# Moving a projection half and the bank assignment in the fused attention and routing stage

### What is the reference?

```python
# first layer, for each block b of 8
xn  = layernorm(x)
q   = xn  @ q_w + q_b                 # 16 heads of 32
k   = ctx @ k_w + k_b                 # only the first 100 rows of ctx are seen (causal mask)
v   = ctx @ v_w + v_b
att = softmax(where(causal, q @ k.T / sqrt(32), -inf))
x   = x + (att @ v) @ o_w + o_b
# routing of the experts that follow
logits = layernorm_gamma_beta(x) @ Wg.T + bg
top-2 experts of each row; each chosen row is written to a slot of its expert
```

### What was edited?

Both halves of a projection are issued one after the other, right after the scores; the half that stood behind the turns of P moves up. VectorE adds both biases in one place. The turned P goes to banks 6 and 7 in turn instead of 0 to 3, so its third and fourth turn wait for ScalarE's copy out of the bank, and the second for the rank read of the routing. The turned x goes to bank 5 instead of 7 and waits for the output's sum into x. The turned rows go to bank 2 instead of 0, router logits and ranks to bank 7 instead of 6. Scores wait for the exponents of the block before instead of for the copies of its turned P.

```diff
 
-                def project_half(g, which, half):
+                def project_pair(g, which, ranked=0):
                     src = xT if which == "q" else ctxT
...
                         pe.wait_ge(w_in[which], 16)
-                    for mo in (2 * half, 2 * half + 1):
-                        for cc in range(DC):
-                            o = 2 * T * (mo % 2)
-                            mm = nc.tensor.matmul(ps[:, 6 + half, o:o + 2 * T],
-                                                  w[which][:, cc, 128 * mo:128 * mo + 128], src[g % 2][:, cc, :],
-                                                  start=cc == 0, stop=cc == DC - 1)
-                    mm.then_inc(pj, 1)
+                    for half in range(2):
+                        if half == 1:
+                            after(pe, rkc, ranked)
+                        for mo in (2 * half, 2 * half + 1):
+                            for cc in range(DC):
+                                o = 2 * T * (mo % 2)
+                                mm = nc.tensor.matmul(ps[:, 6 + half, o:o + 2 * T],
+                                                      w[which][:, cc, 128 * mo:128 * mo + 128], src[g % 2][:, cc, :],
+                                                      start=cc == 0, stop=cc == DC - 1)
+                        mm.then_inc(pj, 1)
 
                 def scores(b):
...
                     if b >= 1:
-                        pe.wait_ge(ts, 4 * b)
+                        pe.wait_ge(e, 4 * b)
                     if b >= 2:
...
                 def turn_probabilities(b):
+                    pe.wait_ge(pjs, (4 * (b // 2) + 4) + (2 + 2 * (b % 2) if block_at(b) else 0))
                     for q in range(4):
                         pe.wait_ge(e, 4 * b + q + 1)
+                        if q == 1:
+                            after(pe, rkc, b - 1)
+                        if q >= 2:
+                            pe.wait_ge(ts, 4 * b + q - 1)
                         for f in range(4):
-                            mm = nc.tensor.transpose(ps[0:T, q, T * f:T * f + T],
+                            mm = nc.tensor.transpose(ps[0:T, 6 + q % 2, T * f:T * f + T],
                                                      P[:, 4 * q + f, :], k.ident[0:T, 0:T])
...
                 def attended(b):
...
                     pe.wait_ge(vs, b + 1)
+                    if b + 3 < B:
+                        pe.wait_ge(xts, b + 4)
                     if b >= 1:
                         pe.wait_ge(os_, b)
-                    else:
-                        pe.wait_ge(obs, 1)
                     for f in range(4):
...
                 def route_turn(b):
                     pe.wait_ge(rn, b + 1)
-                    pe.wait_ge(ts, 4 * min(b + 1, B - 1) + 1)
+                    pe.wait_ge(e, 4 * min(b + 2, B))
                     for cc in range(DC):
-                        mm = nc.tensor.transpose(ps[:, 0, T * cc:T * cc + T], rows[:, b, 128 * cc:128 * cc + 128],
+                        mm = nc.tensor.transpose(ps[:, 2, T * cc:T * cc + T], rows[:, b, 128 * cc:128 * cc + 128],
                                                  k.ident[0:T, 0:T])
...
                 def route_logits(b):
                     pe.wait_ge(rx, b + 1)
+                    pe.wait_ge(ts, 4 * min(b + 2, B))
                     if b >= 1:
...
                     for cc in range(DC):
-                        mm = nc.tensor.matmul(ps[0:T, 6, 0:E], rxT[:, cc, :], wgg[:, cc, :],
+                        mm = nc.tensor.matmul(ps[0:T, 7, 0:E], rxT[:, cc, :], wgg[:, cc, :],
                                               start=cc == 0, stop=cc == DC - 1)
...
                 def route_rank(b):
                     pe.wait_ge(sel_r, b + 1)
-                    nc.tensor.matmul(ps[0:T, 6, 0:E], r.upper[:], r.sel[:], start=True, stop=True)
-                    nc.tensor.matmul(ps[0:T, 6, E:2 * E], ones[0:T, :], r.sel[:], start=True, stop=True).then_inc(rk, 1)
+                    nc.tensor.matmul(ps[0:T, 7, 0:E], r.upper[:], r.sel[:], start=True, stop=True)
+                    nc.tensor.matmul(ps[0:T, 7, E:2 * E], ones[0:T, :], r.sel[:], start=True, stop=True).then_inc(rk, 1)
 
...
                 turn_x(1, 5)
-                project_half(0, "q", 0)
-                project_half(0, "q", 1)
+                project_pair(0, "q")
                 pe.wait_ge(wgs, 1)
...
                 turn_x(2, 5)
-                pe.wait_ge(pjs, 1)
-                project_half(0, "k", 0)
                 pe.wait_ge(pjs, 2)
-                project_half(0, "k", 1)
+                project_pair(0, "k")
                 for b in range(B):
...
                     if block_at(b):
-                        pe.wait_ge(pjs, first_half(*block_at(b)) - 1)
-                        after(pe, rkc, b - 2)
-                        project_half(*block_at(b), 0)
+                        if b >= 1:
+                            pe.wait_ge(ts, 4 * b)
+                        else:
+                            pe.wait_ge(pjs, 4)
+                        project_pair(*block_at(b), ranked=b - 2)
                     values(b)
...
                         if block_at(b):
-                            pe.wait_ge(pjs, first_half(*block_at(b)) + 1)
+                            pe.wait_ge(pjs, first_half(*block_at(b)) + 2)
                         route_logits(b - 2)
...
                     if b + 3 < B:
-                        pe.wait_ge(pjs, first_half(*block_at(b)))
-                        turn_x(b + 3, 7)
+                        if b >= 1:
+                            pe.wait_ge(os_, b)
+                        else:
+                            pe.wait_ge(obs, 1)
+                        turn_x(b + 3, 5)
                     turn_probabilities(b)
-                    if block_at(b):
-                        if b + 3 < B:
-                            pe.wait_ge(xts, b + 4)
-                        else:
-                            pe.wait_ge(pjs, first_half(*block_at(b)))
-                        project_half(*block_at(b), 1)
                     if b >= 1:
...
 
-                def projected(g, which, half):
+                def projected(g, which):
                     if g == 0 and which == "q":
...
                         dve.wait_ge(s, 2 * g - 2)
-                    dve.wait_ge(pj, first_half(g, which) + half + 1)
-                    m = slice(2 * half, 2 * half + 2)
-                    nc.vector.tensor_tensor(dst[g % 2][:, m, :],
-                                            ps[:, 6 + half, 0:4 * T].rearrange("p (m t) -> p m t", m=2),
-                                            bc(bias[:, m], 2 * T), ALU.add).then_inc(pjs, 1)
+                    for half in range(2):
+                        dve.wait_ge(pj, first_half(g, which) + half + 1)
+                        m = slice(2 * half, 2 * half + 2)
+                        nc.vector.tensor_tensor(dst[g % 2][:, m, :],
+                                                ps[:, 6 + half, 0:4 * T].rearrange("p (m t) -> p m t", m=2),
+                                                bc(bias[:, m], 2 * T), ALU.add).then_inc(pjs, 1)
 
                 def context_low(g):
...
                 def route_best(b):
                     dve.wait_ge(lg, b + 1)
-                    nc.vector.tensor_tensor(k.logits[:, b, :], ps[0:T, 6, 0:E], lbias[:], ALU.add).then_inc(lgc, 1)
+                    nc.vector.tensor_tensor(k.logits[:, b, :], ps[0:T, 7, 0:E], lbias[:], ALU.add).then_inc(lgc, 1)
                     dve.wait_ge(lgc, b + 1)
...
                 def route_slot(b):
                     dve.wait_ge(rk, b + 1)
-                    r.slots(nc, dve, own, b, ps[0:T, 6, 0:E], ps[0:T, 6, E:2 * E], rkc, slotted)
+                    r.slots(nc, dve, own, b, ps[0:T, 7, 0:E], ps[0:T, 7, E:2 * E], rkc, slotted)
 
                 def expert_weights_low(i):
...
                 normalise_rows(2)
-                projected(0, "q", 0)
-                projected(0, "q", 1)
+                projected(0, "q")
                 dve.wait_ge(lbm, 1)
...
                 context_low(0)
-                projected(0, "k", 0)
-                projected(0, "k", 1)
+                projected(0, "k")
                 weights_low(1, wv, "v")
...
                     if block_at(b):
-                        projected(*block_at(b), 0)
+                        projected(*block_at(b))
                     if b % 2 == 0 and b // 2 + 1 < PAIRS:
...
                         route_rows(b - 1)
-                    if block_at(b):
-                        projected(*block_at(b), 1)
                 scaled(B - 1)
...
                         nc.scalar.copy(PT[:, 4 * q:4 * q + 4, :].rearrange("p h t -> p (h t)"),
-                                       ps[0:T, q, 0:4 * T]).then_inc(ts, 1)
+                                       ps[0:T, 6 + q % 2, 0:4 * T]).then_inc(ts, 1)
 
                 def attended_high(b):
...
                 def route_turned(b):
                     act.wait_ge(rt, b + 1)
```

(4 more changed lines are left out.)

### What did one profiled run look like?

One profiled execution on the slowest core, in us unless ns is written; L12 is line 12 of the kernel. 1 busy time (PEld: TensorE's weight loads), 2 busy tenths in 40 slices (PEclk: granted clock), 3 DMA queues, 4 the chain that ended last, 5 costly groups with the idle time before them and its releaser, 6 DMA issues. The chain is left out here.

```text
span 1792.8 us, 31610 instructions
## 1 busy us (share of the span) xinstructions
PE 1632.5 (91%) x11976; PEld 1387.5 (77%) x11976; DVE 1083.2 (60%) x1968; ACT 763.5 (43%) x1348; POOL 130.2 (7%) x161
## 2 busy tenths in 40 slices
PE   6998499999999589899999999999999759999983
PEld 5786399999999289588787787878787459999981
DVE  3677566766667553156565565656555456677666
ACT  2434255555555132145454453535444234454430
POOL 1113200000000400200000000000000000000005
PEclk9999599999999889999999999999999779999997
DMA  6951355555665334241110112011112045556534
GB/s 181 403 212 38 120 196 201 203 208 211 211 211 211 99 142 152 74 126 35 32 52 23 49 26 57 19 57 40 35 46 64 10 174 211 209 187 213 211 129 119
DMA packets 86573, 232.82 MB, mean 130 GB/s; under 512 B 33327, under 2 KB 39855, under 8 KB 71375
## 3 DMA queue, kind: packets, MB, share of 16 engines
q1 hardware_dynamic: 75214, 200.16, 32.7%
q0 software_dynamic: 11264, 31.35, 5.4%
HBM read 180.41 MB, written 51.05 MB: 129 GB/s over the span
## 5 line engine op out<-in xcount | busy, mean ns | idle before, releaser
L1733 PE MATMUL banks<-a_ch,a_wm 128*128 128x362 f32 (+1 forms) x1024 | 285.4, 340 | 9.8 <-DVE a_cl L1894 9.8
L1047 DVE TENSOR_TENSOR e_lo<-e_raw,e_hi 128x2048 fp32r<-128x2048 f32 x98 | 224.4, 2290 | 94.9 <-ACT e_hi L1111 94.9
L1010 PE MATMUL banks<-e_xh,e_hi 128*128 128x256 f32 x768 | 217.9, 284 | 4.2 <-DVE e_xl L1063 4.2
L1010 PE MATMUL banks<-e_xl,e_hi 128*128 128x256 f32 x768 | 218.2, 284 | 0.0
L1010 PE MATMUL banks<-e_xh,e_lo 128*128 128x256 f32 x768 | 218.2, 284 | 0.0
L1111 ACT CAST e_hi<-e_raw 128x2048 fp32r<-128x2048 f32 x98 | 186.7, 1905 | 29.4 <-PE banks L1027 29.4
L1733 PEld LDWEIGHTS banks<-a_ch,a_wm 128*128 128x128 f32 x1024 | 185.9, 190 | 11.6 <-DVE a_cl L1894 11.2
L1907 DVE TENSOR_REDUCE a_nmax<-banks 100x1 f32<-100x822 f32 x128 | 123.6, 1007 | 76.1 <-PE banks L1767 76.1
L1733 PE MATMUL banks<-a_cl,a_wm 128*128 128x362 f32 (+1 forms) x512 | 168.7, 330 | 0.0
L1010 PEld LDWEIGHTS banks<-e_xh,e_hi 128*128 128x128 f32 x768 | 147.7, 192 | 10.4 <-issue 4.6
L1027 PE MATMUL banks<-e_hi,e_hh 128*128 128x512 f32 x384 | 152.6, 397 | 0.0
(11 more groups left out here) (278 smaller groups left out, 2980.9 us busy)
## 6 DMA issues: line engine op xcount, KB each, us to landing
e_raw<-wout SPq DMA_DIRECT2D x50, 1024.0 KB, 7.3
e_raw<-w SPq DMA_DIRECT2D x34, 1024.0 KB, 6.6
e_raw<-wgate SPq DMA_DIRECT2D x17, 1024.0 KB, 4.8
e_raw<-wup SPq DMA_DIRECT2D x17, 1024.0 KB, 5.0
slot_rows<-a_zero SPq DMA_DIRECT2D x33, 512.0 KB, 5.9
a_craw<-ctxT SPq DMA_DIRECT2D x32, 361.0 KB
e_xs<-slot_rows SPq DMA_DIRECT2D x18, 512.0 KB, 3.6
slot_outs<-e_y POOLq DMA_DIRECT2D x16, 512.0 KB, 3.2
```

The lines of the kernel that those rows point to most:

```text
L1010: mm = nc.tensor.matmul(ps[:, bank, 0:CAP], w[:, cc, cut], x[:, cc, :], start=t == 0, stop=t == len(terms) - 1)
L1047: nc.vector.tensor_tensor(lo[g % 2][i], raw[q % RAW][:], hi[g % 2][i].bitcast(F32), ALU.subtract)\
L1733: mm = nc.tensor.matmul(ps[:, 6 + half, 0:wide], w[:, cc, cut], x[:, cc, start:start + wide], start=cc == 0 and t == 0, stop=cc == DC - 1 ...
```

### How fast was the old version?

| what | value |
|---|---|
| time, median of 3 runs | 1793.69 us (1793.38 to 1794.58) |
| the profiled execution's own time | 1794.58 us |
| its span | 1792.8 us |
| mean granted TensorE clock | 0.952 |
| TensorE matmul busy | 1632.5 us (91%) |
| VectorE busy | 1083.2 us (60%) |
| ScalarE busy | 763.5 us (43%) |
| GpSimd busy | 130.2 us (7%) |

### What happened to the run time?

Slower: a run takes 1.1% more time than it did.

The changed kernel takes 1811.99 us in the median (1810.24 to 1819.33) against 1794.13 us before: a ratio of 1.0107, 95% interval 1.008 to 1.0136, so it is 0.8 to 1.4% slower. The timed executions of the changed kernel differ by 9 us, those of the kernel before by 1.4 us. The profiled execution of the changed kernel took 1824.01 us (span 1822.3 us), 12 us over that median; its trace shows what is lost, and the timed runs say how much is typical.

The account below looks back on a forecast made before the run. The prediction took in-order TensorE, busy 22.00 of 22.00 us, to bound blocks 1 to 5; 1793.7 + 11.9 (blocks 1 to 5) - 1.0 (block 0) gave about 1804.6, predicted as 1805 us, range 1799 to 1811.

Parts of the forecast that it names:

- The idle time: Blocks 1 to 5, TensorE's wait for the normalised rows: 1.9 us lost in blocks 1 and 2 each, 2.7 in 3 to 5.
- the smaller loss of these two: Blocks 1 and 2: rows taken 0.8 us less by a shorter instruction, both chains ending alike, 1.9 us lost each.
- the bank waits would hide in the gap: After the output product: waits for sum, rank read (1.6 us after it) and copies (about 4.2 us) add nothing.
- the clock term: Gaps in blocks 1 to 5 might lower the granted clock: somewhat more than 1804.6 us, no size given.
- the idle sum: Blocks 1 to 5 together: 11.9 us lost to TensorE's idle time.
- The range: Whole kernel: 1799 to 1811 us around 1805; faster 0.08, within 0.2% 0.07, slower 0.85.
- Block 0 gained: Block 0: moved half takes 4.46 us after 3.32 us idle, but values start about 2.7 us later; gain counted 1 us.
- Blocks 6 and 7 were said to lose nothing: Blocks 6 and 7: no projection, TensorE already has slack (16.74 of 22.00 us busy), so no change.

### Why was the prediction right in its direction and too low in its size?

The prediction was 1805 us, from 1799 to 1811; the changed kernel took 1811.99 us, just above that, and is slower as was said.

**The main cause.** The change takes a half projection (2.90 us of matmuls) out of the place where TensorE waits for VectorE's normalised rows. The chain from the output product to these rows is as long as before (4.26 us from the start of the sum, in block 3 of both profiles), so TensorE, which had been busy without a break in blocks 3 to 5, stands idle there. With this move alone, and all banks as before, the kernel took 1811.87 us, the time of the whole change (1811.99 us), and five waits for the rows held 10.5 us. The idle time then brings a second cost: TensorE's granted clock falls (0.77 to 0.92 in blocks 3 to 5 of the profiled execution, 1.00 before), and the matmuls issued while it is low take longer. With the idle time filled by transposes that nobody reads, the clock was 1.00 in these blocks and the kernel took 1803.97 us in place of 1811.87 (the half moved alone) and 1805.43 in place of 1811.99 (the whole change).

**The idle time was sized rightly.** The prediction gave blocks 1 to 5 a loss of 1.9, 1.9, 2.7, 2.7 and 2.7 us, 11.9 in all. With the idle time of the changed kernel filled, block 0's among it, and the clock at 1.00, these blocks are longer than before by 2.33, 1.32, 2.54, 2.51 and 2.73 us: 11.4 in all, though blocks 1 and 2 by themselves miss by 0.4 and 0.6 us. The step behind the smaller loss of these two, rows ready 0.8 us sooner, was right: their instruction took 0.55 us there and 1.42 us in block 3.

**That the bank waits would hide in the gap was right.** The prediction had the turn of x, the turns of P and the copies wait for their new banks inside the idle time and not on top of it. The changed kernel takes no more than the moved half alone, and its wait for the rows has shrunk to 0.2 us because the waits for the sum, the rank read and the copies stand before it. This holds only together: with the banks alone and the half in its old place, these waits came ahead of the half, nothing hid them, and the kernel took 1819.43 us (with a lower clock, 0.85 in blocks 3 to 5, and 3.5 us of waits for the bank that the half shares with the turned P).

**What failed is the clock term.** The prediction said "somewhat more if the gaps lower the granted clock" and put nothing for it into the sum of 1804.6 us, although the kernel before already showed a clock of 0.73 in a stretch where TensorE was busy for 16.74 of 22.00 us. Measured: with the gaps filled, block 0's among them, the ratio fell from 1.0107 to 1.0058, medians of 1811.99 and 1805.43 us. So filling the idle time, and the higher clock with it, gave back about 6.6 us. About 1.9 us of this is block 0 (23.08 to 21.22 us), which was at a clock of 0.86 before the change too, so that part is no cost of the change. What is left, 11 us, is near the idle sum partly by luck: in that profile block 0 is 3.9 us shorter than before, and blocks 6 and 7 together are 2.6 us longer. In the trace the lowered clock is plainest in the two attention groups behind the gap of block 3: 1.56 us each, with the same 32 matmuls that took 0.89 and 0.87 us, at a granted clock of 0.50 (1.2 GHz) instead of 1.00 (2.4 GHz). The Trainium skill, "TensorE: Matmul & The Clock Gate", section "A second HAM failure mode: psum-queue depth-cycling", tells of a kernel in which TensorE idled briefly between groups of matmuls so often that the clock swung between its two levels. The trace here agrees: the gaps after the output product are 0.2 to 1.8 us each, and the mean clocks of blocks 1 to 5 lie between 0.77 and 1.00.

**The range was too narrow** for the same reason: the lowered clock, it seems, does not come alike in each execution (the timed ones have a mean clock of 0.939 to 0.945 over the whole kernel, the longest the lowest). The kernel before spread over 1.4 us, the changed one over 9 us, and the profiled execution took 12 us more than the median. Its block 5, at a clock of 0.77, is 7.9 us longer than before, while the idle in it is 2.1 us.

**Block 0 and blocks 6 and 7.** Block 0 gained 2.0 us in the profile (25.07 to 23.08) where 1 was said. Its start is not counted in this: it lies between 32.1 and 34.5 us in the seven profiles, and at 34.5 in that of the kernel before, at 32.1 in that of the changed one. Blocks 6 and 7 were said to lose nothing. Block 6 went from 17.02 to 21.27 us at a clock of 0.82, and with the gaps of the earlier blocks filled to 18.05 us at 0.86; with the banks alone, at a clock of 1.00, it took 16.32 us. From the start of block 7 to the next stage it is 48.75 us before, 55.35 after, 50.30 with the gaps filled, and 48.66 with the half moved alone. In that last stretch TensorE's busy time for the same work went from 24.89 to 29.47 us at a mean clock of 0.64 and then 0.59, so most of the loss of blocks 6 and 7 is again the clock. Some 0.6 to 1.6 us behind block 7's start come only with the new banks (49.34 with the banks alone, 49.52 and 50.30 with the gaps filled) and stay unexplained.

What stays open: the fill holds the clock at 1.00 in blocks 1 to 5 in the profiled execution, but executions of the filled kernels still differ by 6 to 11 us, so part of the clock's cost may remain in them. On the other side, part of the 6.6 us is block 0's. How much of the 17.9 us is the clock is known only roughly.

### What carries over to other kernels?

Before moving matmuls out of a loop's tail, ask which wait they cover: the loss here was the length of the chain on the other engine minus what is left to do in front of it, and new waits that fell inside that gap were free, while the same waits in front of real work were not. Where TensorE was gapless at the full clock and the change opens gaps, put the clock into the sum as a term of its own (here filling the gaps gave back 6.6 us, against 11.4 us of idle time), and widen the range upward, because the executions then spread: over 9 us here, against 1.4.

### What did the runs show of the hardware that was not expected?

The granted clock fell in most blocks that had idle gaps of only 0.2 to 2.6 us, but not in each: block 2 of the changed kernel, with 1.85 us idle, stayed at 1.00. With one idle of 2.3 to 2.6 us per block (the half moved alone), blocks 3 to 5 took 21.07, 22.85 and 22.64 us at clocks of 0.95, 0.87 and 0.87; with that idle filled by 24 transposes they took 20.07, 20.31 and 20.08 us at 1.00. Adding work whose result nobody reads thus made the kernel faster, 1803.97 us against 1811.87.
